# Merging fewer weight columns on TensorE, and output rows straight from TensorE in the last chunk, in an early-fusion transformer layer

### What does this kernel compute?

```python
W1m = W1 + jnp.einsum('be,efd->bfd', g, tv_W1)      # F = 2048, D = 512, E = 8
b1m = b1 + g @ tv_b1
W2m = W2 + jnp.einsum('be,edf->bdf', g, tv_W2)
b2m = b2 + g @ tv_b2
lng = ln_g + LN_MERGE * (tv_ln_g - ln_g).sum(axis=0)
lnb = ln_b + LN_MERGE * (tv_ln_b - ln_b).sum(axis=0)
h = jax.nn.relu(jnp.einsum('bsd,bfd->bsf', x, W1m) + b1m[:, None, :])
out = jnp.einsum('bsf,bdf->bsd', h, W2m) + b2m[:, None, :]
res = x + out
mu = res.mean(axis=-1, keepdims=True)
var = res.var(axis=-1, keepdims=True)
return (res - mu) * jax.lax.rsqrt(var + LN_EPS) * lng + lnb
```

### What does the change do?

`W2_BY_TENSOR` goes from 256 to 208 columns: TensorE merges 13 blocks of W2 in a chunk instead of 16 (chunk 0, all of whose columns it merges, stays), and ScalarE's and GpSimd's products and sums of two images go from 2x256 to 2x304 columns. In the last chunk the outputs are no longer made with features on partitions and added to `acc` by VectorE: TensorE transposes `acc` into a PSUM bank and adds the chunk's matmuls to the same bank, with tokens on partitions (`output_rows`, 12 transposes and 9 matmuls of 512 columns for an image). The layer norm reads these banks: VectorE takes the statistics of all four images, ScalarE normalises image 0 and scales images 1 and 2, GpSimd adds three images to `h2` instead of two, and VectorE the last one alone.

```diff
@@ -28,7 +28,7 @@
...
-W2_BY_TENSOR = 2*P
+W2_BY_TENSOR = 13*16
@@ -1060,8 +1058,8 @@
...
-        def turned_bank(b, t):
-            return (NT * b + t) % 2 if b < B - 2 else ((2, 3, 0), (4, 5, 6))[b - B + 2][t]
+        def rows_bank(b, t):
+            return ((0, 1, 4), (5, 6, 7))[b % 2][t]
@@ -1090,7 +1088,7 @@
             return (c, b + 1) if b + 1 < B else (c + 1, 0)
 
         def in_bank(c, k):
-            return ps[:, merge_bank(c, k), :].rearrange("p (b f) -> p b f", b=B)
+            return ps[:, merge_bank(c, k), :].rearrange("p (b f) -> p b f", b=B)[:, :, 0:len(stripes(c, k)) * STRIPE]
@@ -1219,21 +1217,34 @@
                                               hid[:, (B * c + b) % HIDDEN_SLOTS, hk, :], start=(n == 0 and c > 0), stop=(n == 2))
                         m.then_inc(ff2_mm, 1)
 
-                def turn_rows(b):
-
-
-                    pe.wait_ge(added, 2 * (B * (CHUNKS - 1) + b) + 2)
-                    if b == 0:
-
-                        pe.wait_ge(low, first_unit(CHUNKS - 1) + units(CHUNKS - 1))
+                def output_rows(b):
+
+                    c = CHUNKS - 1
+                    pe.wait_ge(low, first_unit(c) + units(c))
+                    pe.wait_ge(pool_low, B * (c - 1) + b + 1)
+                    pe.wait_ge(hid_low, B * c + b + 1)
+
+                    pe.wait_ge(added, 2 * (B * (c - 1) + b) + 2)
+                    slot = (B * c + b) % HIDDEN_SLOTS
                     for t, (at, n) in enumerate(TILES):
-                        if turned_bank(b, t) < 2 and NT * b + t >= 2:
-
-                            pe.wait_ge(turned, min(NT * b + t, NT * (B - 2)) - 1)
+                        if b == 0 and t == 2:
+
+                            pe.wait_ge(added, 2 * (B * c - 1) + 1)
+                        if b == 1 and t == 0:
+                            pe.wait_ge(added, 2 * B * c)
+                        if b == 2:
+
+                            pe.wait_ge(scaled, t + 1)
+                        if b == 3:
+                            pe.wait_ge(scaled, NT + t + 1)
+                        bank = ps[0:n, rows_bank(b, t), :]
                         for dc in range(DC):
-                            m = pe.transpose(ps[0:n, turned_bank(b, t), dc * P:(dc + 1) * P],
-                                             acc[:, b, dc, at:at + n], ident[:])
-                        m.then_inc(accT_mm, 1)
+                            pe.matmul(ps[0:n, rows_bank(b, t), dc * P:(dc + 1) * P], acc[:, b, dc, at:at + n], ident[:],
+                                      start=(dc == 0), stop=False, is_transpose=True, skip_group_check=True)
+                        for k, (wk, hk) in enumerate(PARTS):
+                            m = pe.matmul(bank, hid[:, slot, hk, at:at + n], w2[c % 2][:, wk, b, :],
+                                          start=False, stop=(k == 2), skip_group_check=True)
+                        m.then_inc(rows_mm, 1)
@@ -1256,10 +1267,10 @@
                             hidden_units(c + 1, 0)
                         for k in AFTER[b] if more else ():
                             merge(c + 1, k)
-                        outputs(c, b)
-                        if not more and b:
-                            turn_rows(b - 1)
-                turn_rows(B - 1)
+                        if more:
+                            outputs(c, b)
+                        else:
+                            output_rows(b)
@@ -1293,36 +1305,22 @@
                         act.wait_ge(ff2_mm, 2 * (B * (c - 2) + b) + 2)
                     nc.scalar.copy(w2[c % 2][:, 0, b, W2_D:], sums[c % 2][:, b]).then_inc(pool_high, 1)
 
-                def copy_rows(b):
+                def root_of_variance(b):
+                    act.wait_ge(moments_ready, b + 1)
+                    nc.scalar.activation(std[b][:], moments[b][:, :, 1], ACT.Sqrt, bias=epsilon[:]).then_inc(std_ready, 1)
+
+                def normalise_rows(b):
+                    act.wait_ge(rstd_ready, b + 1)
                     for t, (at, n) in enumerate(TILES):
-                        act.wait_ge(accT_mm, NT * b + t + 1)
-                        sums_out = {"accum_out": row_sums[b][0:n, t:t + 1]} if b < B - 2 else {}
-                        nc.scalar.activation(y[b][0:n, t, :], ps[0:n, turned_bank(b, t), :], ACT.Copy,
-                                             **sums_out).then_inc(turned, 1)
-
-
-                unused = [sums[t // 2][:, t % 2 * 2:t % 2 * 2 + 2].rearrange("p b d -> p (b d)") for t in range(NT)]
-
-                def square_rows(b):
-                    act.wait_ge(centred, b + 1)
-                    act.wait_ge(pool_low, B * (CHUNKS - 1))
-                    if b:
-                        act.wait_ge(squared_rows, NT * b)
+                        nc.scalar.activation(y[b][0:n, t, :], ps[0:n, rows_bank(b, t), :], ACT.Identity,
+                                             bias=shifts[0:n, t:t + 1], scale=rstd[b][0:n, t:t + 1]).then_inc(scaled, 1)
+
+                def scale_rows(b):
+                    act.wait_ge(rstd_ready, b + 1)
                     for t, (at, n) in enumerate(TILES):
-                        nc.scalar.activation(unused[t][0:n], y[b][0:n, t, :], ACT.Square,
-                                             bias=centres[b][0:n, t:t + 1],
-                                             accum_out=squares[b][0:n, t:t + 1]).then_inc(squared_rows, 1)
-
-                def normalise_rows(b):
-                    act.wait_ge(shifted, b + 1)
-                    for t, (at, n) in enumerate(TILES):
-                        nc.scalar.activation(y[b][0:n, t, :], y[b][0:n, t, :], ACT.Identity, bias=shifts[b][0:n, t:t + 1],
+                        act.wait_ge(gained, NT * (b - 1) + t + 1)
+                        nc.scalar.activation(y[b][0:n, t, :], ps[0:n, rows_bank(b, t), :], ACT.Copy,
                                              scale=rstd[b][0:n, t:t + 1]).then_inc(scaled, 1)
-
-                def root_of_variance(b):
-                    ready, done, count = (var_ready, std_ready, b + 1) if b < B - 2 else (late_var, late_std, b - B + 3)
-                    act.wait_ge(ready, count)
-                    nc.scalar.activation(std[b][:], var_eps[b][:], ACT.Sqrt).then_inc(done, 1)
 
@@ -1368,16 +1366,12 @@
                             pool_high_part(*sum_of)
                         make_products(before + rest)
                         if not more and b == 1:
-                            copy_rows(0)
-                        if not more and b == 2:
-                            copy_rows(1)
-                square_rows(0)
-                root_of_variance(0)
-                normalise_rows(0)
-                square_rows(1)
+                            root_of_variance(0)
+                            normalise_rows(0)
+                root_of_variance(1)
+                scale_rows(1)
                 root_of_variance(2)
-                root_of_variance(1)
-                normalise_rows(1)
+                scale_rows(2)
                 root_of_variance(3)
@@ -1397,27 +1391,24 @@
                 for m in range(ADDS * (CHUNKS - 1)):
...
-                for b in range(B - 2):
+                for b in range(LATE):
                     pool.wait_ge(h2_ld[b], 16 * NT)
                     for t, (at, n) in enumerate(TILES):
                         pool.wait_ge(scaled, NT * b + t + 1)
                         if b == 0:
                             nc.gpsimd.tensor_tensor(y[b][0:n, t, :], y[b][0:n, t, :], norm_gain[0:n, :], ALU.mult).then_inc(multiplied, 1)
                             pool.wait_ge(multiplied, t + 1)
-                        else:
-                            pool.wait_ge(multiplied_late, t + 1)
                         nc.gpsimd.tensor_tensor(h2[b][0:n, t, :], h2[b][0:n, t, :], y[b][0:n, t, :],
                                                 ALU.add).then_inc(y_ready, 1)
@@ -1434,8 +1425,9 @@
                     if c:
                         dve.wait_ge(base_ld[c % 2], 16 * ((c + 1) // 2))
                     dve.wait_ge(merge_mm, first_unit(c) + k + 1)
-                    shared = base[c % 2][:, k // DC, k % DC * P:(k % DC + 1) * P]
-                    dve.tensor_tensor(in_bank(c, k), in_bank(c, k), shared.unsqueeze(1).to_broadcast([P, B, P]),
+                    width = len(stripes(c, k)) * STRIPE
+                    shared = base[c % 2][:, k // DC, k % DC * P:k % DC * P + width]
+                    dve.tensor_tensor(in_bank(c, k), in_bank(c, k), shared.unsqueeze(1).to_broadcast([P, B, width]),
                                       ALU.add).then_inc(based, 1)
@@ -1482,52 +1474,43 @@
                     dve.tensor_tensor(w2[c % 2][:, 1, b, W2_D:], sums[c % 2][:, b],
                                       w2[c % 2][:, 0, b, W2_D:].bitcast(F32), ALU.subtract).then_inc(pool_low, 1)
 
-                def rows_of(b, t, n):
-                    return y[b][0:n, t, :] if b < B - 2 else ps[0:n, turned_bank(b, t), :]
-
-
-                def centre(b):
```

(115 more changed lines are left out.)

### What does the profiler show before the change?

The page is one execution under the profiler, slowest core; times in us unless marked ns, Lnnn a source line. Parts: engine busy times, 40 slices in busy tenths (PEclk is TensorE's granted clock), DMA queues, the critical chain, the costliest instruction groups (busy, mean ns, idle before and its releaser), DMA issues.

```text
span 709.0 us, 13178 instructions; the slowest of 8 cores (703.3 to 709.0 us)
## 1 busy us (share of the span) xinstructions
PE 668.8 (94%) x4771; PEld 608.6 (86%) x4771; DVE 505.4 (71%) x927; ACT 449.3 (63%) x1069; POOL 342.5 (48%) x263
## 2 busy tenths in 40 slices
PE   8988999999999898999999999999999999999970
PEld 4767778887878776799999999999999999999970
DVE  3794774367357536164798889988898889988767
ACT  3446550873386273237678878787878878787561
POOL 2432201402020200227668787787878787877315
PEclk9998999999999799999999999999999999999995
DMA  9900004000200260198855776668655776585103
GB/s 229 277 2 1 1 1 138 1 1 24 81 0 1 86 214 0 37 276 257 238 170 180 229 241 170 198 196 266 191 192 179 245 235 172 192 236 154 58 7 126
DMA packets 25218, 97.54 MB, mean 138 GB/s; under 512 B 3250, under 2 KB 3378, under 8 KB 21826
## 3 DMA queue, kind: packets, MB, share of 16 engines
q1 hardware_dynamic: 25122, 96.67, 44.6%
q10 hardware_dynamic: 32, 0.03, 0.0%
HBM read 89.98 MB, written 6.72 MB: 136 GB/s over the span
## 4 chain that ended last, share of the span: by engine, by line
PE 52%; DVE 2%; DMA 2%; ACT 1%; issue 0%; DVEq 0%; SPq 0%
PE ps L1184 23%; PE ps L1197 14%; PE ps L1218 13%; DMA base<-shared_W 2%; PE ps L1245 1%; DVE out_stats L1506 1%; DVE tv_pool L1516 0%; DVE tv L1523 0%; PE ps L1234 0%; ACT sums L1312 0%; PE ps L1216 0%; DVE products L1530 0%; ACT tv_pool L1300 0%; DVE tv L1530 0%; PE ps L1239 0%
## 5 line engine op out<-in xcount | busy, mean ns | idle before, releaser
L1395 POOL TENSOR_TENSOR sums<-sums,products 128x512 f32<-128x512 f32 x210 | 273.6, 1329 | 100.7 <-ACT products L1339 67.3
L1339 ACT ACTIVATE products<-tv_pool,pool_gates 128x256 f32<-128x256 f32 x420 | 187.5, 505 | 3.3 <-DMA tv_pool<-tv_W_pool 3.0
L1184 PE MATMUL ps<-gates,tv 128*128 128x64 f32 x1536 | 181.9, 271 | 0.8 <-DVE w L1443 0.8
L1184 PEld LDWEIGHTS ps<-gates,tv 128*128 128x128 f32 x1536 | 180.9, 192 | 1.5 <-issue 1.0
L1271 ACT CAST w<-ps 128x512 fp32r<-128x512 f32 x98 | 57.5, 586 | 89.2 <-DVE ps L1438 86.8
L1218 PE MATMUL ps<-hid,w 128*128 128x274 f32 x768 | 112.8, 293 | 0.0
L1218 PEld LDWEIGHTS ps<-hid,w 128*128 128x128 f32 x768 | 102.3, 189 | 0.0
L1443 DVE TENSOR_TENSOR w<-ps,w 128x512 fp32r<-128x512 f32 x98 | 67.3, 687 | 24.4 <-ACT w L1271 23.6
L1461 DVE TENSOR_TENSOR acc<-ps,acc 128x546 f32<-128x546 f32 x120 | 83.3, 714 | 0.1
L329 POOL TENSOR_TENSOR h<-h,norm_bias 98x512 f32<-98x512 f32 (+1 forms) x12 | 15.1, 1284 | 137.3 <-DVE rows L809 137.3
L1438 DVE TENSOR_TENSOR ps<-ps,base 128x512 f32<-128x512 f32 x98 | 67.4, 688 | 6.1 <-PE ps L1184 6.0
(11 more groups left out here) (174 smaller groups left out, 949.9 us busy)
## 6 DMA issues: line engine op xcount, KB each, us to landing
tv<-tv_W SPq DMA_DIRECT2D x90, 512.0 KB, 7.9
tv_pool<-tv_W_pool SPq DMA_DIRECT2D x16, 1024.0 KB, 6.3
base<-shared_W SPq DMA_DIRECT2D x16, 512.0 KB, 7.4
x_scratch<-xT SPq DMA_DIRECT2D x2, 1096.0 KB, 6.3
x<-x_scratch SPq DMA_DIRECT2D x2, 1096.0 KB, 14.1
v<-w_qkv SPq DMA_DIRECT2D x2, 1024.0 KB, 17.9
tv<-tv_W SPq DMA_DIRECT2D x1, 2048.0 KB, 12.1
raw_patches<-x SPq DMA_DIRECT2D x3, 588.0 KB
```

Source lines behind the costliest of these rows:

```text
L1184: m = pe.matmul(in_bank(c, k)[:, :, n * STRIPE:(n + 1) * STRIPE], lhs, gates[:], start=True, stop=True)
L1339: nc.scalar.activation(products[:, n // 2 % PRODUCTS, k], tv_pool[tc % 2][:, e], ACT.Copy, scale=pool_gates[:, 2 * pair + k, e:e + 1]).the ...
L1395: nc.gpsimd.tensor_tensor(total, total, products[:, m % PRODUCTS], ALU.add).then_inc(pooled, 1)
```

### What were the times without the change?

| what | before |
|---|---|
| median of 3 runs (range) | 711.76 us (710.88 to 713.41) |
| the profiled execution, its own time | 710.92 us |
| its span on the slowest core | 709.0 us (cores 703.3 to 709.0) |
| TensorE busy, mean granted clock of the cores | 668.8 us (94%), 0.965 to 0.976 |
| VectorE, ScalarE, GpSimd busy | 505.4, 449.3, 342.5 us |
| DMA | 97.54 MB, mean 138 GB/s |

### What was predicted before the run?

The prediction took TensorE to bound the feed-forward part from 350 us to the last chunk. It summed 8.7 us from the chunks and 9.3 us from the end to 18 us, 711.8 to 694 us, range 688.5 to 703 us.

### What happened to the run time?

Slower: a run takes 3.5% more time than it did.

The changed kernel takes 736.09 us (735.21 to 737.38), the kernel before on the same chip 711.32 us: a ratio of 1.0346, 95% interval 1.0315 to 1.0376, so 24.8 us slower. The forecast was 694 us.

What follows compares the result with a forecast made beforehand.

Steps and rivals of the forecast that it cites:

- the 45 merged blocks: Middle chunks: 3 of 48 merged blocks leave TensorE in each of 15 chunks, 9.7 us, all on the path.
- GpSimd just fit: Chunks: GpSimd's additions get 304/256 of the columns, 31.0 us in 40 become 36.8, so about 95% busy.
- VectorE come to about 90%: Chunks: with the chunk 3% shorter, VectorE, like ScalarE, would be busy about 90% of the time.
- halves that come late from ScalarE: Chunks: ScalarE, making its products in program order, may bring TensorE's halves late; 1 us taken off the gain.
- way to the other side: Chunks: GpSimd's 2.5 us waits beside 21.4 us adding make 23.9 us each, 718 us total; slower at chance 0.04.
- the new end: Last chunk: 10.7 us of VectorE's work goes or moves ahead, TensorE's 2.5 us more partly hidden; 9.3 us gained.

### Why was the prediction wrong?

**The main cause.** Each chunk took 25.37 us instead of the 22.28 us that TensorE needs, because two of VectorE's operations on the sums, the first term of a sum and its low part, read two tensors in SBUF and wait for the GpSimd addition that is running. With 304 columns the additions are longer (1.50 us median instead of 1.29). VectorE meets one about as often as before (83 of 120 operations begin during an addition, 80 before) but waits longer each time. Two things show it. First, each of the 83 ends 329 to 342 ns after the end of the addition that it met, however long it took, from 564 to 1,774 ns; the others took 461 to 533 ns. Second, in the run in which only those two operations were replaced by reductions that read a single SBUF tensor (they leave out the gate, the shared weight and the subtraction), with the same columns and GpSimd's additions as wide, a chunk took 22.31 us and the kernel 696.5 us, where the changed kernel took 736.1. With only the first terms replaced it was 23.68 us and 712.1 us. A first term with one input is by itself some 0.06 us shorter, about 0.25 us in the four of a chunk, which does not account for the 3.1 us. The Trainium skill, page "SBUF — State Buffer", section "SBUF: two separate sides", has the rule, an exclusive lock held for the whole instruction, and the traces agree: the one-input form took 451 to 470 ns in all 60 cases, the two-input form 521 to 1,774 ns.

**How it reaches TensorE.** Over four chunks VectorE was busy 80.12 us before (20.0 a chunk) and 88.11 after (22.0). First terms went from 4.35 to 5.6 us a chunk, low parts of the sums from 1.9 to 3.05; narrower operations on the last merged unit gave 0.4 back. Counted with the durations of the operations that met no addition, VectorE's own work is the same in both kernels, an estimate of 17.3 us a chunk, and its waits inside operations went from 2.7 to 4.7 us. VectorE works in a fixed order, and the first terms stand between adding the shared weights to a merged unit and that unit's low part. Timeline of the changed kernel, in order of time:

```profile
615.04 9.65 POOL L1389 TENSOR_TENSOR sums<-sums,products 128x608 f32<-128x608 f32 x6 [1.43 <-ACT products L1337]
...
618.03 1.78 PE L1195 MATMUL ps<-xT,w 128*128 128x274 f32 x12
...
621.43 0.68 DVE L1430 TENSOR_TENSOR ps<-ps,base 128x512 f32<-128x512 f32 x1
622.03 3.00 DVE L1469 SCALAR_TENSOR_TENSOR sums<-tv_pool,pool_gates,base 128x304 f32<-128x304 f32 x2
...
624.95 0.68 DVE L1435 TENSOR_TENSOR w<-ps,w 128x512 fp32r<-128x512 f32 x1
...
625.77 1.30 PE L1182 MATMUL ps<-gates,tv 128*128 128x64 f32 x10 [2.66 <-DVE w L1435]
```

TensorE has merged the unit and goes on to hidden units at 618.03; VectorE reaches the unit at 621.43 and spends 3.0 us on two first terms whose own work is 1.04. They end at 625.03, 0.34 us behind the last of GpSimd's six additions (624.69), and TensorE stands for 2.66 us until the bank is free. The same place before the change:

```profile
618.58 0.68 DVE L1443 TENSOR_TENSOR w<-ps,w 128x512 fp32r<-128x512 f32 x1
...
620.06 1.89 PE L1184 MATMUL ps<-gates,tv 128*128 128x64 f32 x16
```

There the low part was done at 619.26 us, 0.8 us before TensorE needed the bank. So TensorE was full, but with only 0.8 us to spare, although VectorE was idle 2.9 us of every 22.93.

**Step by step.**

- The prediction had TensorE bound the chunks before and after, and counted 9.7 us for the 45 merged blocks taken off it. The size is right: where nothing held TensorE (the run with both operations replaced) a chunk took 0.62 us less than before the change, 9.3 us in 15 chunks. It was lost because TensorE stopped being the limit.
- It had GpSimd just fit, about 95% busy. Right in kind: once VectorE's operations did not wait, GpSimd added all 608 columns in chunks of 22.31 us, 92% busy (81.68 of 89.22 us).
- It had VectorE come to about 90% and took only 1 us off the gain, for halves that come late from ScalarE. This is the step that failed. VectorE's work was scaled by its columns and held against its share of busy time, and the wait for GpSimd's additions was not a term. Measured, VectorE was busy 22.0 us a chunk, 99% of the 22.28 us that TensorE needs; TensorE stood for VectorE 25.8 us in all, and a chunk took 25.37 us. The sign was visible before the change: first terms took 1.04 us each on average where the shortest took 0.47 (468/892/1519 ns), and the excess was a wait that grows with GpSimd's work. And an engine that hands over to ScalarE and back within a fixed order is not free until 100%.
- It named ScalarE as what may bring the halves late. That was not the cause: with ScalarE's products at 256 columns and all else as changed a chunk still took 25.4 us.
- Its way to the other side (slower at a chance of 0.04) was: if GpSimd keeps 2.5 us of waits a chunk beside 21.4 us of adding, the time is 718 us. That was the right side by the wrong mechanism, and too small. (By its own rows the adding would have been 21.1 us: 36.8 in 40 us, in a chunk of 22.9.) GpSimd did stand at 21.5 us of adding and 3.85 us of waiting, but with VectorE's operations replaced the same additions took 20.4 us and the waits 1.9. So part of the adding was itself a wait for VectorE: 67 of the 210 additions took over 1.6 us in the changed kernel, none over 1.53 us with both operations replaced. Waits of an engine that gets its inputs from the late one cannot be told from capacity by adding them up.
- It gave the new end 9.3 us, from 10.7 us of VectorE's work that goes and up to 2.5 us more for TensorE. Right in kind and nearly in size: with the end alone the kernel took 703.9 us beside 712.4, 8.5 us less. In the traces the stretch behind TensorE's last matmul went from 20.9 to 11.4 us, 9.5 less, and the one from the second image's hidden units to there from 17.3 to 18.4 us, 1.1 more.

The sum after: the end -8.3, eleven middle chunks +26.9, the start and the other chunks +6.0, together +24.6 us of span (709.0 to 733.6). Of the 6.0 us, 4.65 lie ahead of the eleven chunks, 2.6 of these already by the end of the attention, which was not changed (its last matmuls of `probs` and `v` begin at 269.0 and 271.6 us); why, no run shows.

What stays open: how the remaining 1.4 us a chunk of the run with only the first terms replaced divide. They went both when the low parts of the sums were replaced and, but for 0.1 us, when GpSimd's additions were cut to 256 columns. In that run TensorE stood mostly for VectorE's additions to `acc` (5.8 us in 11 waits between 350 and 660 us), which leaves VectorE's order of work as the limit and does not say which operation made it late.

### What carries over to other kernels?

Before giving GpSimd more columns, look at min/median/max of every VectorE operation that reads two SBUF tensors beside it. Where the median or the maximum is far above the minimum, see whether the long ones end a fixed time behind the end of a GpSimd operation: here they did (0.33 us), and their waits grew with GpSimd's work while VectorE's own work stayed the same. Look for the slack where VectorE hands to the bounding engine (here 0.8 us), not in its share of busy time. Matmuls accumulated onto transposes in one PSUM bank, so that the last chunk's outputs need no later addition or turn, were worth having by themselves (8.5 us here): the two parts of this change should have been timed apart.

### What did the runs show of the hardware that was not expected?

A one-element-axis reduction on VectorE (one SBUF input) beside GpSimd's additions took 451 to 470 ns for 128x304 floats, without a single stretched case, while a subtraction of the same size with two SBUF inputs reached 1,582 ns in the same run. The stretched two-input operations ended 329 to 342 ns behind an addition of 608 columns, at whatever point of the addition they had begun.

Behind five of the seven waits of about 2.6 us TensorE's granted clock fell to about half for 3 to 4 us; behind the waits of 1.3 us it stayed full. Stretches of 2 us of the changed kernel, behind the wait that ended at 651.1 us:

```profile
652.00:654.00 2.00, 2.00 (x11) 2.00 (x11) 1.97 (x4) 2.00 (x5) 0.00 (x0) 0.55 1.00 401
654.00:656.00 2.00, 2.00 (x12) 2.00 (x11) 1.21 (x3) 2.00 (x6) 1.75 (x2) 0.60 0.83 307
```

That is near 1.2 of 2.4 GHz. It made no chunk longer: chunks with and without it took 25.35 to 25.40 us, and the next wait for VectorE was only shorter (1.3 to 1.6 us instead of 2.6). Here the fall of the clock cost nothing, because VectorE held the round.
